# Second attention: stacked values and squares of a head, and one buffer for the normed tiles

### What does this kernel compute?

```python
def _phi(x, proj):                       # DK = 64, M = 128
    xn = x / DK ** 0.25
    u = jnp.einsum('bhtd,md->bhtm', xn, proj)
    sq = 0.5 * jnp.sum(xn * xn, axis=-1, keepdims=True)
    return jnp.exp(u - sq) / jnp.sqrt(jnp.asarray(M, x.dtype)) + EPS

Q, K, V = (heads(Wq, bq), heads(Wk, bk), heads(Wv, bv))   # 16 heads of 64
qf = _phi(Q, proj)
kf = _phi(K, proj)
# chunks of 128 tokens
S_prev = jnp.cumsum(kv, axis=2) - kv
A = jnp.einsum('bhncm,bhnem->bhnce', qf, kf) * mask
out = (inter_num + intra_num) / (inter_den + intra_den + EPS)[..., None]
x = x + out @ Wo.T + bo
```

### What does the change do?

A head's two matmuls of 64 rows become one of 128 rows. There are two operands each for queries (`qz`) and keys (`kz`), one for the upper heads and one for the lower: a head's 64 rows of values keep their partitions, and its squares lie in the other 64. The projection and the -0.5 are stacked likewise (`proj0`, `proj1`). An evacuation of query or key products, of 128 partitions, becomes two of 64 partitions into different tiles, and so do the squares. The key squares no longer go through `am`. The additional tile takes the place of `rx`: from tile 4 on all tiles are normed in buffer 0, and residual tiles of even number lie in buffer 1. So the load of a tile to be normed waits for the norm of the tile ahead of it, and the norm of the second tile of a group, and its statistics, come later in the programs of ScalarE and VectorE.

```diff
--- before.py
+++ after.py
@@ -92,11 +92,11 @@
 
 
 SB_AB = [("xln", [128, 2 * C], BF16), ("xnT", [128, 2048], BF16), ("qT", [128, 2048], BF16),
-         ("kT", [128, 2048], BF16), ("qsq", [128, 2048], BF16), ("qfT", [128, 4096], BF16),
+         ("kT", [128, 2048], BF16), ("qz", [128, 2048], BF16), ("qfT", [128, 4096], BF16),
          ("kfT", [128, 4096], BF16), ("kf", [128, 2048], BF16), ("am", [128, 2048], BF16), ("mask", [128, 128], BF16),
-         ("projb", [128, 128], BF16), ("nhalf", [128, 128], BF16), ("bqk", [128, 16], F32), ("gx", [128, 76], F32),
+         ("proj0", [128, 128], BF16), ("proj1", [128, 128], BF16), ("bqk", [128, 16], F32), ("gx", [128, 76], F32),
          ("v65", [128, 2 * 1040], BF16), ("sf", [128, 1040], F32), ("s16", [128, 1040], BF16), ("ob", [128, C], BF16),
-         ("obT", [128, C], BF16), ("rx", [128, C], F32)]
+         ("obT", [128, C], BF16), ("kz", [128, 2048], BF16)]
 
 
 SB_FF = [("yb", [128, C], F32), ("xq16", [128, C], F16), ("xqT", [128, C], BF16), ("b2r", [128, C], F32),
@@ -150,9 +150,12 @@
     x3 = g["x3"][:].rearrange("p (a q) -> p a q", q=257)
     sa, pn, th, gT, ek, dec, decr = g["sa"], g["pn"], g["th"], g["gT"], g["ek"], g["dec"], g["decr"]
 
-    xnT, qT, kT, qsq, qfT, kfT, kf, am, s16, sf, obT, ob = (g["xnT"], g["qT"], g["kT"], g["qsq"], g["qfT"], g["kfT"],
-                                                            g["kf"], g["am"], g["s16"], g["sf"], g["obT"], g["ob"])
-    projb, nhalf, bqk, projf = g["projb"], g["nhalf"], g["bqk"], g["kf"][:, 0:256].bitcast(F32)
+    xnT, qfT, kfT, kf, am, s16, sf, obT, ob = (g["xnT"], g["qfT"], g["kfT"], g["kf"], g["am"], g["s16"], g["sf"],
+                                               g["obT"], g["ob"])
+
+    qz, kz, projz = (g["qT"], g["qz"]), (g["kT"], g["kz"]), (g["proj0"], g["proj1"])
+    bqk, projf = g["bqk"], g["kf"][:, 0:256].bitcast(F32)
+    ROWS = (slice(0, 64), slice(64, 128))
     hb, b2r, yb, xq16, xqT, hq16, hqT = (g["hbuf"], g["b2r"], g["yb"], g["xq16"], g["xqT"], g["hq16"], g["hqT"])
 
     b1s = (g["b1r"][:], W[:, 0:8192].bitcast(F32))
@@ -183,7 +186,14 @@
         return g["v65"][:, 1040 * (t % 2):1040 * (t % 2) + 1040]
 
     def resid(c):
-        return xs(1) if c == 14 else xs(2) if c % 2 else g["rx"][:]
+        return xs(2) if c % 2 else xs(1)
+
+
+    def norm_slot(t):
+        return t % 2 if t < 4 else 0
+
+    def norm_count(t):
+        return 16 * (t // 2 + 1) if t < 4 else 16 * (t - 1)
 
     def proj_rhs(wi, ic, oh):
         return W[:, 8192 * wi + 1024 * ic + 512 * oh:8192 * wi + 1024 * ic + 512 * oh + 512]
@@ -336,8 +346,8 @@
 
     def attn_b_dma(e):
         def load_norm(t):
-            e.wait_ge(S["a_bln"], t - 1)
-            e.dma_start(out=xs(t % 2), in_=r2v[:, t, :]).then_inc(S["d_bi%d" % (t % 2)], 16)
+            e.wait_ge(S["a_bln"], t if t > 4 else t - 1)
+            e.dma_start(out=xs(norm_slot(t)), in_=r2v[:, t, :]).then_inc(S["d_bi%d" % norm_slot(t)], 16)
 
         def load_resid(c):
             e.dma_start(out=resid(c), in_=r2v[:, c, :]).then_inc(S["d_br%d" % (c % 2)], 16)
@@ -351,8 +361,9 @@
         load_norm(3)
         for q in (2, 3):
             e.wait_ge(S["d_xs%d" % q], 64)
+        load_resid(1)
+        e.wait_ge(S["a_bln"], 4)
         load_resid(0)
-        load_resid(1)
         for gg in range(8):
             if gg:
                 store(2 * gg - 1)
@@ -362,10 +373,9 @@
                 load_norm(2 * gg + 5)
             if gg == 6:
                 e.wait_ge(S["a_bln"], 16)
-                load_resid(14)
                 e.dma_start(out=xs(0), in_=r3v[:, 0, :]).then_inc(S["d_xl0"], 16)
             store(2 * gg)
-            if gg < 6:
+            if gg < 7:
                 load_resid(2 * gg + 2)
             if gg == 6:
                 e.wait_ge(S["p_qk"], 64)
@@ -373,7 +383,7 @@
                     load_bias(e, 1, j)
                 e.wait_ge(S["p_uf"], 120)
                 e.dma_start(out=b2r[:], in_=dr["b2_rep"]).then_inc(S["d_fc"], 16)
-                e.wait_ge(S["d_bs0"], 112)
+                e.wait_ge(S["p_uf"], 128)
                 e.dma_start(out=ident16[:], in_=dr["c_ident16"]).then_inc(S["d_fc"], 16)
         e.dma_start(out=xs(1), in_=r3v[:, 1, :]).then_inc(S["d_xl1"], 16)
         store(15)
@@ -732,16 +742,10 @@
                 e.wait_ge(S["a_uf"], 16 * gq + 2 * j - 4)
             if j == 4:
                 e.wait_ge(S["v_ksq"], gq + 1)
-            xT, sq = (qT, qsq) if j < 4 else (kT, am)
-            for k in range(2):
-                blk = 2 * (j % 4) + k
-                for lhs, rhs in ((projb, xT), (nhalf, sq)):
-                    for p in (0, 1):
-                        m = e.matmul(pb[PAIR[j % 3][p]][:, 256 * k:256 * k + 256], lhs[64 * p:64 * p + 64, :],
-                                     rhs[64 * p:64 * p + 64, 256 * blk:256 * blk + 256],
-                                     start=(lhs is projb), stop=(lhs is nhalf))
-                        if k == 1 and lhs is nhalf:
-                            m.then_inc(S["p_uf"], 1)
+            xz, o = qz if j < 4 else kz, 512 * (j % 4)
+            for p in (0, 1):
+                e.matmul(pb[PAIR[j % 3][p]][:], projz[p][:], xz[p][:, o:o + 512], start=True,
+                         stop=True).then_inc(S["p_uf"], 1)
 
 
         def values(t):
@@ -1097,7 +1101,7 @@
                 e.wait_ge(S["p_bxt"], t - 1)
             else:
                 e.wait_ge(S["a_xq"], 16)
-            e.activation(g["xln"][:, 1024 * (t % 2):1024 * (t % 2) + 1024], xs(t % 2), Act.Identity,
+            e.activation(g["xln"][:, 1024 * (t % 2):1024 * (t % 2) + 1024], xs(norm_slot(t)), Act.Identity,
                          bias=gx[:, o + 16:o + 17], scale=gx[:, o + 15:o + 16]).then_inc(S["a_bln"], 1)
 
         def x_evac(t):
@@ -1110,15 +1114,19 @@
 
         def qk_evac(gq, b):
             e.wait_ge(S["p_qk"], 8 * gq + b + 1)
-            xT = qT if b < 4 else kT
+            xz = qz if b < 4 else kz
             for half in range(2):
                 blk = 2 * (b % 4) + half
-                m = e.activation(xT[:, 256 * blk:256 * blk + 256], pb[QKB[gq > 0][b]][:, 256 * half:256 * half + 256],
-                                 Act.Identity, bias=bqk[:, 2 * b + half:2 * b + half + 1], scale=SCB)
+                for p in (0, 1):
+                    m = e.activation(xz[p][ROWS[p], 256 * blk:256 * blk + 256],
+                                     pb[QKB[gq > 0][b]][ROWS[p], 256 * half:256 * half + 256], Act.Identity,
+                                     bias=bqk[ROWS[p], 2 * b + half:2 * b + half + 1], scale=SCB)
             m.then_inc(S["a_qk"], 1)
             if b == 3:
                 e.wait_ge(S["a_qk"], 8 * gq + 4)
-                e.activation(qsq[:], qT[:], Act.Square).then_inc(S["a_qsq"], 1)
+                for p in (0, 1):
+                    m = e.activation(qz[p][ROWS[1 - p], :], qz[p][ROWS[p], :], Act.Square)
+                m.then_inc(S["a_qsq"], 1)
 
         def features(gq, j):
             for p in (0, 1):
@@ -1167,8 +1175,6 @@
                     kf_evac(c + 1)
                     qk_evac(gg + 1, 4)
                     qk_evac(gg + 1, 5)
-                    if gg < 6:
-                        norm(c + 5)
                 else:
                     e.wait_ge(S["p_bv"], 32)
                     x_quant(e, 16)
@@ -1177,6 +1183,8 @@
                 if gg < 7:
                     qk_evac(gg + 1, 6)
                     qk_evac(gg + 1, 7)
+                if gg < 6:
+                    norm(c + 5)
                 o_evac(c + 1)
             if gg < 7:
                 for j in range(5):
@@ -1534,8 +1542,8 @@
 
     def attn_b_vector(e, step, after):
         def stats(t):
-            o, r = 24 * (t % 2), xs(t % 2)
-            e.wait_ge(S["d_bi%d" % (t % 2)], 16 * (t // 2 + 1))
+            o, r = 24 * (t % 2), xs(norm_slot(t))
+            e.wait_ge(S["d_bi%d" % norm_slot(t)], norm_count(t))
             step(e.bn_stats(out=gx[:, o:o + 6], in_=r[:, 0:512]))
             step(e.bn_stats(out=gx[:, o + 6:o + 12], in_=r[:, 512:1024]))
             after()
@@ -1613,9 +1621,10 @@
 
         def key_squares(gq):
             e.wait_ge(S["a_qk"], 8 * gq + 8)
-            if gq:
-                e.wait_ge(S["p_nd"], 6 * gq)
-            e.tensor_tensor(out=am[:], in0=kT[:], in1=kT[:], op=Alu.mult).then_inc(S["v_ksq"], 1)
+            for p in (0, 1):
+                m = e.tensor_tensor(out=kz[p][ROWS[1 - p], :], in0=kz[p][ROWS[p], :], in1=kz[p][ROWS[p], :],
+                                    op=Alu.mult)
+            m.then_inc(S["v_ksq"], 1)
 
         den, rcp = gx[:, 44:60], gx[:, 60:76]
         e.wait_ge(S["v_hq"], 64)
@@ -1623,12 +1632,15 @@
         e.wait_ge(S["v_ready"], 2)
         stats(0)
         stats(1)
-        e.memset(nhalf[:], -0.5)
+        for p in (0, 1):
+            e.memset(projz[p][ROWS[1 - p], :], -0.5)
         shift(0)
         shift(1)
         e.wait_ge(S["d_bc"], 80)
         e.tensor_scalar_mul(out=bqk[:], in0=bqk[:], scalar1=SCB)
```

(10 more changed lines are left out.)

### What did one profiled run look like?

One profiled execution on the slowest core, in us unless ns is written; L12 is line 12 of the kernel. 1 busy time (PEld: TensorE's weight loads), 2 busy tenths in 40 slices (PEclk: granted clock), 3 DMA queues, 4 the chain that ended last, 5 costly groups with the idle time before them and its releaser, 6 DMA issues.

```text
span 1855.9 us, 31365 instructions; the slowest of 8 cores (1840.7 to 1855.9 us)
## 1 busy us (share of the span) xinstructions
PE 1630.0 (88%) x11044; PEld 936.2 (50%) x11044; DVE 1197.0 (64%) x2119; ACT 1006.7 (54%) x1360; POOL 231.0 (12%) x244
## 2 busy tenths in 40 slices
PE   1587877766899999999988888888979999999998
PEld 1465555543454545444456656665634545444544
DVE  3376778777767677776734454445667676767773
ACT  2486777755545545455545555555535455454543
POOL 1000100000212111111101101001111121111110
PEclk9698988777999999999998899999989999999999
DMA  9997465654057101011030111111310101010100
GB/s 172 250 310 234 148 186 180 205 181 138 12 107 143 46 24 46 30 40 41 28 105 1 69 69 69 69 61 44 127 57 24 46 24 46 24 46 24 46 23 24
DMA packets 57992, 163.33 MB, mean 88 GB/s; under 512 B 5856, under 2 KB 6112, under 8 KB 57840
## 3 DMA queue, kind: packets, MB, share of 16 engines
q1 hardware_dynamic: 46064, 132.49, 21.6%
q0 software_dynamic: 11776, 28.84, 7.8%
HBM read 147.16 MB, written 31.46 MB: 96 GB/s over the span
## 4 chain that ended last, share of the span: by engine, by line
PE 66%; DVE 12%; DMA 9%; issue 6%; ACT 3%; SPq 1%; POOL 1%; DVEq 0%; ACTq 0%; POOLq 0%
PE pb L660 24%; PE pb L647 22%; PE pb L715 3%; DMA warena<-wv_t 2%; DMA r_hbm<-xt 2%; DMA xt<-r_hbm 2%; DMA w<-w_t 2%; PE pbf L756 2%; PE pbf L636 2%; PE pb L756 1%; PE pb L549 1%; PE pb L636 1%; PE pbf L774 1%; DVE sa L1315 1%; PE pb L774 1%
## 5 line engine op out<-in xcount | busy, mean ns | idle before, releaser
L647 PE MATMUL pb<-w,xqT 128*128 128x512 fp8e4 x2048 | 472.9, 382 | 7.4 <-DVE hbuf L1475 4.4
L660 PE MATMUL pb<-w,hqT 128*128 128x512 fp8e4 x2048 | 452.0, 379 | 0.0
L660 PEld LDWEIGHTS pb<-w,hqT 128*128 128x128 bf16 x2048 | 199.1, 98 | 234.3
L647 PEld LDWEIGHTS pb<-w,xqT 128*128 128x128 bf16 x2048 | 196.4, 98 | 224.7 <-issue 15.2
L1056 ACT ACTIVATE hbuf<-hbuf 128x1024 f32<-128x1024 f32 x128 | 134.8, 1053 | 145.0 <-DVE hbuf L1475 141.2
L1050 ACT ACTIVATE hqT<-pb,cst 128x1024 bf16<-128x1024 f16 x64 | 71.3, 1115 | 174.3 <-PE pb L636 174.3
L1061 ACT ACTIVATE sqjunk<-hbuf 128x1024 bf16<-128x1024 f32 x128 | 135.1, 1056 | 9.1 <-ACT hbuf L1056 0.4
L1475 DVE SCALAR_TENSOR_TENSOR hbuf<-pb,fx,b1r 128x512 f32<-128x512 f32 x128 | 94.0, 748 | 65.5 <-PE pb L647 62.9
L1475 DVE SCALAR_TENSOR_TENSOR hbuf<-pb,warena 128x512 f32<-128x512 f32 x128 | 94.0, 748 | 65.4 <-PE pb L647 62.6
L715 PE MATMUL pb<-xnT,warena 128*128 128x256 bf16 x1024 | 128.0, 288 | 4.1 <-ACT kT L1116 3.5
L715 PEld LDWEIGHTS pb<-xnT,warena 128*128 128x128 bf16 x1024 | 103.8, 103 | 23.0 <-issue 5.5
(11 more groups left out here) (245 smaller groups left out, 2516.5 us busy)
## 6 DMA issues: line engine op xcount, KB each, us to landing
w<-w_t SPq DMA_DIRECT2D x32, 1024.0 KB, 16.4
xt<-r_hbm SPq DMA_DIRECT2D x53, 512.0 KB, 4.1
w<-w_t SPq DMA_DIRECT2D x34, 512.0 KB, 7.6
r_hbm<-xt SPq DMA_DIRECT2D x25, 512.0 KB, 2.6
stage<-w_t SPq DMA_DIRECT2D x22, 512.0 KB, 6.8
y<-xt SPq DMA_DIRECT2D x16, 512.0 KB, 2.9
r_hbm<-xt POOLq DMA_DIRECT2D x8, 512.0 KB, 7.0
xt<-x POOLq DMA_DIRECT2D x8, 512.0 KB, 10.3
```

Of the source, the lines that this page charges most:

```text
L647: m = e.matmul(pb[cb % 4][:], xqT[:, 128 * ic:128 * ic + 128], W8[:, 4096 * cb + 512 * ic:4096 * cb + 512 * ic + 512], start=(ic == 0), st ...
L660: m = e.matmul(pb[4 + oh][:], hqT[:, 128 * hc:128 * hc + 128], W8[:, o:o + 512], start=(hc == 0), stop=(hc == 31))
```

### How long did it take before?

| | before |
|---|---|
| time, median of 3 executions | 1947.27 us |
| the 3 executions | 1947.27, 1949.19, 1854.95 us |
| the profiled execution | 1856.89 us |
| its span on the slowest core | 1855.9 us |
| TensorE matmuls busy | 1630.0 us (88%) |
| VectorE busy | 1197.0 us (64%) |
| ScalarE busy | 1006.7 us (54%) |
| GpSimd busy | 231.0 us (12%) |
| chain that ended last: TensorE | 66% |
| chain that ended last: VectorE | 12% |
| chain that ended last: DMA | 9% |
| chain that ended last: issue | 6% |
| chain that ended last: ScalarE | 3% |
| mean granted clock of TensorE, by core | 0.942 to 0.957 |

### Faster or slower?

New time over old: 1.0058, so slower.

The kernel after takes 1.0058 of the time of the kernel before (95% interval 1.0044 to 1.0071). The medians of 21 executions each are 1868.12 us and 1856.51 us: the change costs 10.8 us (1856.51 x 0.0058), where 4 us less were forecast. The median of 1947.27 us of the first three executions of before came from a state in which one die runs at a lower clock; the ratio leaves such executions out.

A forecast was written before the change was run, and what follows sets the result against it. TensorE was taken to set the pace of the second attention's groups. Features saving 4 us and the later norm 4, less 4 lost at the first group, gave 4 us less than 1856.89: 1853 us, range 1839 to 1872.

The forecast's parts named there:

- The step that failed: Second attention: ScalarE's added 8.6 us a group falls nearly all into idle time, as ScalarE waits 0.91 us between blocks.
- The group that was read: Second attention: one two-tile group of 50.2 us, TensorE busy 43.35, ScalarE 27.97, VectorE 26.16, taken as basis for the sum.
- The price of a half: ScalarE in each group: half the rows cost the same, adding 0.84 us per block and 1.91 for the square, 8.6 us.
- Ahead of the first group: Before the first group, without idle room: longer square and key evacuations hold the features back by about 4 us.
- The feature matmuls: Second attention: four full matmuls replace sixteen per two blocks, saving 0.06 us a block, 0.5 a group, 4 over eight.
- The later norm: The 1.25 us norm no longer precedes the output's evacuation, saving 0.6 us a group, 4 us over seven.
- The rival: Doubled evacuations hold up key blocks and features by 3.5 us in each of eight groups: 1881 us; no separate chance given.

### Why was the prediction wrong?

The main cause is that ScalarE's evacuations and squares were cut in halves of 64 rows, each at the price of 128, and where no later wait for a load covers it, TensorE waits for what is behind them. The kernel before with nothing but these cuts took 1.0097 of its time (18 us more); the changed kernel with ScalarE's work put back took 0.9955 (8 us less than before), with buffers, order and stacked matmuls as in the change.

The forecast was 1853 us, 4 us less than before, with a range of 1839 to 1872 us; the kernel took 1868 us, 10.8 us more than before. That lies inside the range, but only because the range was wide: the change went the other way.

The second attention runs in eight groups of two tiles, here 0 to 7. **The step that failed** is the one that put the added ScalarE work into idle time: TensorE delivers a block in about 1.75 us and ScalarE waits 0.91 us before the next one, so nearly all of the work was to cost nothing. It compared rates. TensorE does not only make blocks; between them it waits for the evacuation of a certain one, to reuse its bank for scores, for transposes or for the next product. ScalarE, meanwhile, ran without a break from the last query blocks through the squares (and in group 0 the first norm) to the key evacuation: 16.8 us in group 0 and 15.2 in group 6 from the evacuation of one tile's key features to that of the next tile's, where it had been 14.5 and 11.9. In these two groups, which have no load wait, TensorE waited 5.7 and 4.9 us for ScalarE instead of 1.7 and 1.3 (medians of 8 cores), and the granted clock fell from 0.97 and 1.00 to 0.93 and 0.96. Together that made groups 0 and 6 longer by 5.4 and 6.2 us. The squares weigh more than the blocks: in the kernel before with the evacuations alone in halves these groups grew by 2.4 and 2.1 us, and halving the squares as well added 3.7 and 3.4.

**The group that was read was not typical of the cost.** The sum rested on a group in the middle. In groups 1 to 5 VectorE waits 5 to 7 us for a load issued behind a store; that wait is what sets their length, and the longer ScalarE work ran beside it. They came out 1.0 us shorter on average after the change. With the load issued ahead of the store, the kernel before fell to 0.9878 of its time and its groups to 44.5 us, but the changed kernel, with its load moved likewise, came to 1.0101 with groups of 51.0 us. The wait, not idle room on ScalarE, had made the change look nearly free there. Groups 0 and 6, which load nothing late, paid in full, and no row of theirs was read.

**The price of a half was mis-sized too.** The forecast counted 0.84 us more for a block and 1.91 for the square, 8.6 us in a group. Half the rows do cost the same, 0.47 us. But eight of them in a row took 3.85 us in the kernel with the halves alone, 0.48 from start to start, where six of 128 rows took 2.28 us before, 0.37 from start to start. A block went from 0.84 (0.75 in a run) to 1.92 us, and a group gained 10.5 to 11 us of ScalarE work.

**Ahead of the first group** 4 us were forecast, for longer squares and key evacuations that hold the features back. 2.65 were measured, and 3.0 in the kernel before with the halves alone; TensorE's waits for ScalarE in this stretch rose from 4.4 to 8.1 us. The mechanism was right.

**The feature matmuls** were forecast to save 0.5 us a group, for instructions and not columns. Two blocks went from 0.98 to 0.86 us, 0.06 a block as forecast, and the groups without a load wait shrank by 0.4 and 0.7 us beside the kernel before with only the buffers and the order of the change. So the price of a group held. That it adds up to 4 us over eight groups is not shown: with the stacked matmuls added, and ScalarE's work as before, the whole time was 0.9955 of before, and 0.9955 without them.

**The later norm** was forecast to save 0.6 us a group, 4 us over seven groups; only six norm tiles. The kernel before with only the buffers and the order of the change gained 8 us (0.9955, interval 0.9939 to 0.9971), about 0.9 us in each group that norms tiles. The mechanism was right in the 0.6 us that TensorE no longer waited for the output's evacuation; the rest of the gain was not foreseen and its cause is open.

**The rival** of the prediction, doubled evacuations that hold up every group by 3.5 us, 1881 us in all, named the right cause and missed where it acts. The loss came in two groups and ahead of them, not in eight; a sum that had weighed it by the groups without another wait would have come nearer.

On the price of an operation, the Trainium skill, in ScalarE: Activation LUTs, section What ACT_TABLE_LOAD costs, gives about 280 ns + 0.833 ns for each of N columns, for 128 rows and a bias of one value per row; by this an evacuation of 256 columns takes an estimated 493 ns. The trace agrees within 5%, with 470 ns for 128 rows, and shows the same 470 ns for 64 rows. The same section lets operations that follow one another overlap by about 93 ns. The 128-row evacuations here do, by about 100 ns (six in 2.28 us); the 64-row ones do not (eight in 3.85 us), and there the measurement decides.

On the features, the Trainium skill, in TensorE: Matmul & The Clock Gate, section Why this matters for your kernels, holds that a matmul of 32 rows takes as long as one of 128 and that the gain comes from tiles of the array at work side by side. The trace agrees for 64 rows: the two halves of a pair start 3 to 4 ns apart, sixteen matmuls of 64 rows and 256 columns took 0.98 us on the chain, and the four full ones that replaced them, with half as many columns in all, 0.86 us.

### What carries over to other kernels?

Stacking operands to fill the 128 rows saves next to nothing where half-row matmuls already run in pairs, and it is paid for by the engine that writes the stack: count its operations by columns, not by rows, and ask which of them another engine waits for. A share of 58% says nothing about that. Before a cost is booked as hidden in a group, find what ends the group, and read also the groups that lack this wait: a change that is nearly free beside a late load costs in full once the load is repaired: here 11 us with the late load, and 47 with the early one.

### What did the runs show of the hardware that was not expected?

ScalarE operations of 128 rows that follow one another begin before the last has ended (six of 0.47 us in 2.28 us); halves of 64 rows that alternate between the upper and the lower partitions do not (eight of 0.47 us in 3.85 us). It makes no difference whether they write one tile or two. Whether the half or the alternation does it, no run here separates. The timeline rows of the kernel with the halves alone show it:

```profile
1307.67 3.85 ACT L1117 ACTIVATE qT<-pb,bqk 64x256 bf16<-64x256 f32 x8 [0.50 <-PE pb L715]
```

The granted clock of TensorE can fall after two waits of 1.16 and 1.33 us with work between them: the 32 matmuls behind them took 5.32 us at a mean clock of 0.68, where they took 3.66 us at 1.00. It is not bound to happen: in the kernel with the halves alone, group 6 had waits of the same length on all eight cores, and three of them kept a clock of 1.00.
